# Four conditioned layers on eight cores: x and first weights issued by ScalarE, vectors made per sequence and spread by DMA, the last layer by tiles, bases on VectorE, a new order

## What was changed

- ScalarE issues the loads of x and of the first up weights. SP's order puts the other up weights and the first layer's down weights early; rows, attention weights and bases come later. The generator has three input buffers.
- alpha_a, alpha_f, alpha_f * out_b and the shift are computed once per sequence on 64 partitions (8 copies each), stored, and spread over all tokens by a transfer. Biases are turned and spread by a transfer too, with no products by ones.
- Base additions go from GpSimd to VectorE. The feed-forward output, the last layer's x and its products go by tiles, the fp32 high and low parts have eight places in place of four, and each engine has a new order.
- The Newton roots have one operation less; the last two tiles take a root of ScalarE with one correction.

```diff
@@ SP
-                load_x(0)
                 load_small()
                 load_gain()
-                load_x(1)
-                load_up_weights(0)
-                load_rows()
-                load_qkvo()
                 load_up_weights(1)
                 load_condition()
                 load_up_weights(2)
+                load_up_weights(3)
+                load_down0()
+                store_biases()
+                load_rows()
+                load_gen(0)
+                load_biases()
+                load_ff(0)
+                load_out()
+                store_vectors()
+                load_gen(1)
...
+                load_gen(3)
+                load_ff(1)
+                load_qkvo()
+                load_gen(4)
+                load_ff(2)
+                flush(0)
+                load_gen(5)
+                load_gen(6)
+                place_v(0)
...
+                load_gen(15)
+                flush(5)
+                load_base()
+                load_down()
                 flush(6)
                 flush(7)
                 load_up()
@@ ACT
+                load_x(0)
+                load_first_weights()
+                load_x(1)
@@ SP, new
+                def store_vectors():
+                    sp.wait_ge(seq_taken, 2)
+                    sp.wait_ge(half_taken, 1)
+                    sp.wait_ge(seq_made, 3)
+                    sp.dma_start(spread, seqv[:].rearrange("p v h d -> p (v h d)")).then_inc(vec_stored, 16)
+                def load_vectors(g):
+                    if g == 0:
+                        sp.wait_ge(vec_stored, 16)
+                    for t in range(2 * g, 2 * g + 2):
+                        copies = spread[span(t, 2 * COPIES)].unsqueeze(1).broadcast_to([2 * COPIES, NB, 4 * D])
+                        sp.dma_start(vec[:, t].rearrange("p v d -> p (v d)"), copies).then_inc(vec_in[g], 16)
@@ PE, products by token and by ones, and what stands in their place
-                def condition_by_token(v, g):
...
-                    for i in range(2):
-                        nc.tensor.matmul(r[g][:, span(i, D)], ctok[rows_, span(2 * g + i, P)], cW[rows_, (ALPHA_A, ALPHA_F, SHIFT3)[v]],
-                                         start=True, stop=True).then_inc(vec_psum, 1)
+                def sequence_vectors():
...
+                    for half in range(2):
+                        at = span(half, COND)
+                        nc.tensor.matmul(r[half][0:NB * COPIES, 0:P], cond_copies[at], cW[at, V_ALPHA_A], start=True, stop=True)
+                        nc.tensor.matmul(r[half][0:NB * COPIES, P:3 * P], cond_copies[at], cW[at, V_ALPHA_F:].rearrange("p v n -> p (v n)"),
+                                         start=True, stop=True).then_inc(seq_psum, 1)
@@ DVE, from POOL
+                def add_base_up(g):
+                    if g == 0:
+                        dve.wait_ge(wu_in, 32)
+                        dve.wait_ge(base_made, 4)
+                    nc.vector.tensor_tensor(wu[:, seqs(g)], wu[:, seqs(g)], over_second(base_in[:, 2], GB), ALU.add).then_inc(wu_ready, 1)
@@ PE, order of the second half, in part
+                generate(14)
+                feed_output(0,6,1)
                 gate_value(1,2)
+                feed_output(0,7,0)
+                feed_output(0,7,1)
+                generate(15)
                 gate_value(1,3)
                 gate_value(1,4)
                 gate_value(1,5)
+                turn_last(0)
+                feed_output(1,0,0)
...
+                feed_output(1,7,0)
+                keep_x(0,0)
+                feed_output(1,0,1)
...
+                turn_last(1)
+                feed_output(1,6,1)
+                feed_output(1,7,1)
+                up_last(0,0)
+                up_last(0,1)
+                turn_last(2)
                 down_last(1)
-                keep_x(1)
-                up_last(1)
+                down_last(2)
+                keep_x(1,0)
+                keep_x(1,1)
+                up_last(1,0)
+                up_last(1,1)
@@ DVE, end
+                leave_ff(1,0)
+                offset_x(1,0)
+                add_base_up(0)
+                add_base_up(1)
+                leave_ff(1,1)
                 statistics(0,0)
                 statistics(0,1)
                 center(0,0)
                 center(0,1)
+                offset_x(1,1)
+                last_root()
                 statistics(1,0)
                 statistics(1,1)
+                last_variance(0)
                 center(1,0)
+                finish(0,0)
+                root_of_sqrt(0)
...
```

More of the change, by code:

```diff
@@ L235, in nth, with ff_bank @@
             return kind * GROUPS + g
+        def ff_bank(g, i):
+            return score[:, 3 if g and not i else 2, span(i, D)]
         def seqs(g):
@@ L250, in _, with load_small, load_gain, store_biases @@
             def _(sp):
-                def load_x(g):
-                    sp.dma_start(xT_in[g][:], xT[g]).then_inc(x_in[g], 16)
+                def load_small():
+                    sp.dma_start(sm[:], small).then_inc(small_in, 16)
+                def load_gain():
+                    sp.dma_start(cW[:, SCALE0], condW[:, SCALE0].rearrange("c (h n) -> h c n", h=HALVES)).then_inc(gw_in, 16)
+                def store_biases():
+                    sp.wait_ge(bias_taken, 1)
+                    sp.dma_start(biases.rearrange("v h p -> (v h) p"), bias_row[:]).then_inc(bias_out, 16)
+                def load_biases():
+                    sp.wait_ge(bias_out, 16)
+                    for n, to in enumerate((ob_row, bu_row)):
+                        sp.dma_start(to[:], biases[n].rearrange("h p -> (h p)").unsqueeze(0).broadcast_to([P, D])).then_inc(bias_in, 16)
                 def load_up_weights(i):
@@ L258, in load_ff @@
                     sp.dma_start(ff_raw[:, i], ffT[i]).then_inc(ff_in[i], 16)
[L260 to L264, removed]
                 def load_condition():
-                    sp.dma_start(cW[0:COND, GAMMA_A:], condW[:, GAMMA_A:]).then_inc(cw_in, 16)
-                    sp.dma_start(cW[COND:COND + 1, SHIFT3], rows[0:1, LIN_B]).then_inc(lin_in, 16)
+                    for half in range(HALVES):
+                        sp.dma_start(cW[span(half, COND), V_GAMMA_A:], condW[:, V_GAMMA_A:, span(half, P)]).then_inc(cw_in, 16)
                 def load_down0():
@@ L346, in _ @@
                 load_up_weights(2)
-                load_base()
[L348 to L378, removed]
+                load_up_weights(3)
[8 more added lines that the diff above has]
+                load_gen(1)
+                load_gen(2)
+                load_gen(3)
[7 more added lines that the diff above has]
+                place_v(0)
+                flush(1)
+                load_gen(7)
+                flush(2)
+                load_vectors(0)
+                load_gen(8)
+                load_ff(3)
+                place_v(1)
+                load_gen(9)
+                load_vectors(1)
+                load_gen(10)
+                flush(3)
+                load_gen(11)
+                load_gen(12)
+                flush(4)
+                load_gen(13)
+                load_gen(14)
+                load_gen(15)
+                flush(5)
+                load_base()
+                load_down()
                 flush(6)
-                load_down()
                 flush(7)
@@ L677, in relu, with take_x2T @@
-                def relu(g):
-                    act.wait_ge(down_ready, g + 1)
-                    if g:
-                        act.wait_ge(up_ready, 2 * g)
-                    nc.scalar.activation(narrow[:], r0[:, 0:GT], ACT.Relu, bias=bd).then_inc(relu_ready, 1)
-                take_x(0)
+                    nc.scalar.activation(f_hi[g][:, m], f_h[:, n % 2], ACT.Copy).then_inc(f_high, 1)
+                def take_x2T(u):
+                    act.wait_ge(last_turned, u + 1)
+                    if u == 0:
+                        act.wait_ge(y_ready, TILES)
+                    nc.scalar.activation(x2T[u][:].rearrange("p t n -> p (t n)"), turn_bank[u][:, 0:len(parts[u]) * D], ACT.Copy).then_inc(x2T_ready, 1)
@@ new lines, in relu, with first_sqrt, last_sqrt @@
+                def relu(u):
+                    act.wait_ge(down_ready, u + 1)
+                    nc.scalar.activation(narrow[u][:], down_bank[u][:, 0:len(parts[u]) * P], ACT.Relu, bias=bd).then_inc(relu_ready, 1)
+                def first_sqrt():
+                    act.wait_ge(set_dve, 1)
+                    nc.scalar.activation(spare[:], mean1[:, 0:1], ACT.Sqrt)
+                def last_sqrt(i):
+                    act.wait_ge(l_newton, ROOT_OPS + LAST_OPS * i + 1)
+                    nc.scalar.activation(l_root[:, 0, 2 + i:3 + i], l_root[:, 2, 2 + i:3 + i], ACT.Sqrt).then_inc(l_sqrt, 1)
@@ new lines, in _ @@
+                round_out(0)
+                gelu(1,2,0)
+                take_quantized(0,0,0)
+                round_ff(0)
+                quantize(0,1)
+                gelu(1,2,1)
```

(183 more changed lines are left out.)

562 lines of the change are left out of this document (260 added, 302 removed).

## The computation

```python
# layer 0: rmsnorm with scale cond @ norm_w.T + 1, gated gelu (1024), |max| quantized to 127 steps, ternary down weights
h = x * ((cond @ norm_w.T + 1)[:, None] * rsqrt(mean(x*x) + 1e-6))
val, gate = split(h @ up_w.T); h = val * gelu(gate)
x = act_quant(h) @ weight_quant(down_w).T + x
# layer 1: attention of 16 heads of 16, then swiglu
x = x + (t @ attn_alpha_w.T)[:, None] * attention(gamma_a * rmsnorm(x) + beta_a)
n = gamma_f * rmsnorm(x) + beta_f
x = x + (t @ ffn_alpha_w.T)[:, None] * (silu(n @ gate_w.T) * (n @ hidden_w.T) @ out_w.T + out_b)
# layer 2: a bottleneck of 128 whose weights are generated per sequence
Wd_b = Wd + 0.1 * (h_lang @ Wdd.T + bdd).reshape(B, 128, 256)
Wu_b = Wu + 0.1 * (h_lang @ Wdu.T + bdu).reshape(B, 256, 128)
x = x + relu(x @ Wd_b.T + bd) @ Wu_b.T + bu
# layer 3: layernorm, weight, bias, and tanh(cond @ lin_w.T + lin_b), then weight and bias again
```

## Baseline

| | before |
|---|---|
| runs, us | 178.05, 179.94, 180.91; median 179.94 |
| profiled execution: span of the slowest core, us | 178.8 (cores 171.0 to 178.8) |
| mean granted TensorE clock, core 7 | 0.930 |
| busy, us: PE / DVE / ACT / POOL | 144.7 / 93.1 / 80.9 / 46.1 |
| generator products (L1300) | 128 records, 17.0 us |
| generator loads | 16 of 1 MB, 7.7 us to landing, PE waits 2.4 us for them |
| stores of generated / loads of wd | 5.7 us / 7.3 us to landing |
| DMA | 31.50 MB, mean 176 GB/s |

### One profiled run, no edit

How to read it: one execution, slowest core, us unless ns; L and a number is a source line. 1 busy time by engine, 2 the same in 40 slices (tenths; PEclk the granted TensorE clock), 3 DMA queues, 4 the chain that set the end, 5 groups by cost and what they waited for, 6 DMA issues and landing times.

```text
span 178.8 us, 3196 instructions; the slowest of 8 cores (171.0 to 178.8 us)
## 1 busy us (share of the span) xinstructions
PE 144.7 (81%) x1236; PEld 111.5 (62%) x1236; DVE 93.1 (52%) x216; ACT 80.9 (45%) x158; POOL 46.1 (26%) x35
## 2 busy tenths in 40 slices
PE   0919499999799898998926998599699599999850
PEld 0707378668456473864906665397589499999520
DVE  1552651894554538442001376612989946332984
ACT  2241685654574796424970226637244115342110
POOL 0200080006350702000950003705916800020200
PEclk9996786999999999999996999969999969999995
DMA  3899999027966994999984288996470000000011
GB/s 93 224 286 217 371 309 322 20 35 172 269 215 242 321 301 147 359 262 325 299 266 152 42 309 290 352 296 161 106 157 4 0 0 4 0 0 0 4 59 59
DMA packets 11185, 31.50 MB, mean 176 GB/s; under 512 B 1313, under 2 KB 6114, under 8 KB 8738
## 3 DMA queue, kind: packets, MB, share of 16 engines
q1 hardware_dynamic: 11170, 31.30, 57.8%
HBM read 28.14 MB, written 2.62 MB: 172 GB/s over the span
## 4 chain that ended last, share of the span: by engine, by line
PE 40%; DMA 18%; DVE 14%; ACT 10%; issue 9%; SPq 6%; DVEq 0%; ACTq 0%
PE score L1202 9%; PE score L1203 8%; DMA up_raw<-in_upT 8%; PE score L1204 8%; DMA out_raw<-in_outT 6%; DMA ff_raw<-in_ffT 4%; PE gen_bank L1300 3%; PE r L1243 3%; SPq L296 3%; ACT h L592 2%; PE r L1505 2%; PE r L1423 2%; DVE f_lo L1037 2%; DVE tok L971 1%; SPq L306 1%
## 5 line engine op out<-in xcount | busy, mean ns | idle before, releaser
L1202 PE MATMUL score<-n_hi,ff_hi 128*128 128x256 f32 x64 | 19.8, 309 | 2.7 <-DVE f_h L1031 2.0
L1202 PE MATMUL score<-up_hi,n_hi 128*128 128x512 f32 x32 | 15.4, 481 | 7.7 <-DVE n_lo L929 3.7
L1203 PE MATMUL score<-n_lo,ff_hi 128*128 128x256 f32 x64 | 19.3, 301 | 0.0
L1204 PE MATMUL score<-n_hi,ff_lo 128*128 128x256 f32 x64 | 19.1, 299 | 0.0
L1300 PE MATMUL gen_bank<-gin,gen_cond 128*32 128x512 f32 x128 | 17.0, 604 | 2.4 <-DMA gin<-in_genW 2.4
L1037 DVE TENSOR_TENSOR f_lo<-f_h,f_hi 128x256 fp32r<-128x256 f32 x16 | 13.3, 847 | 10.3 <-ACT f_hi L668 10.3
L1202 PEld LDWEIGHTS score<-n_hi,ff_hi 128*128 128x128 f32 x64 | 13.3, 208 | 5.2 <-issue 3.4
L609 ACT ACTIVATE gout<-gen_bank 128x512 f32<-128x512 f32 x16 | 9.5, 595 | 14.0 <-PE gen_bank L1300 13.1
L1202 PEld LDWEIGHTS score<-up_hi,n_hi 128*128 128x128 f32 x32 | 7.0, 220 | 13.0 <-DVE n_lo L929 4.1
L936 DVE SCALAR_TENSOR_TENSOR h<-score,rstd,gel 128x256 f32<-128x256 f32 x16 | 7.4, 481 | 14.0 <-ACT gel L564 14.0
L1203 PE MATMUL score<-up_lo,n_hi 128*128 128x512 f32 x32 | 14.4, 449 | 0.0
(11 more groups left out here) (166 smaller groups left out, 333.1 us busy)
## 6 DMA issues: line engine op xcount, KB each, us to landing
gin<-in_genW SPq DMA_DIRECT2D x16, 1024.0 KB, 7.7
up_raw<-in_upT SPq DMA_DIRECT2D x4, 512.0 KB, 14.7
generated<-gout SPq DMA_DIRECT2D x32, 64.0 KB, 5.7
ff_raw<-in_ffT SPq DMA_DIRECT2D x4, 512.0 KB, 9.5
qkvo<-in_qkvoT SPq DMA_DIRECT2D x1, 1024.0 KB, 10.8
down_raw<-in_downT SPq DMA_DIRECT2D x1, 1024.0 KB, 21.0
out_raw<-in_outT SPq DMA_DIRECT2D x1, 1024.0 KB, 11.6
wd<-generated SPq DMA_DIRECT2D x2, 512.0 KB, 7.3
```

What stands on the lines that cost most here:

```text
L1202: nc.tensor.matmul(out_, w_hi, a_hi, start=start, stop=False, skip_group_check=quiet)
L1203: nc.tensor.matmul(out_, w_hi, a_lo, start=False, stop=False, skip_group_check=quiet)
L1204: return nc.tensor.matmul(out_, w_lo, a_hi, start=False, stop=stop, skip_group_check=quiet)
```

## Forecast, written ahead of the run

TensorE bounds most of the kernel. Gains of 6.7 (start), 5.2 (work), 3 and 1 (middle), 1.5 and 0.7 (end) sum to 18.1 us; less 4 given back, net 14: 179.9 - 14 = 166 us, range 160 to 174.

## Timing with the edit

Faster: a run takes 12.2% less time than it did.

| | before | after |
|---|---|---|
| median, us | 180.43 (4 runs) | 158.18 (4 runs) |
| ratio to before | | 0.878, 95% interval 0.867 to 0.889 |
| profiled execution, slowest core, us | 178.8 | 156.5 |
| PE / DVE / ACT / POOL busy, us | 144.7 / 93.1 / 80.9 / 46.1 | 129.8 / 87.5 / 77.3 / 26.9 |
| DMA | 31.50 MB, 176 GB/s | 34.24 MB, 219 GB/s |

In some runs the cores of one die are slower (171.95 us, one of the four runs after), and from here on times are of the other runs: 156.3 to 158.6 us after, median 157.8, against medians of 179.2 to 179.8 before on the three chips of the experiments.

What follows compares the result with a forecast made beforehand.

Steps and rivals of the forecast that it cites:

- 4 us given back: Cost set against the gains: four base additions of about 1.2 us each on VectorE, and a later last generator, 4 us.
- The wait of 2.7 us for the second chunk of up weights goes: Start: TensorE waits 2.7 us for this chunk's low part, behind rows and attention weights; sending these chunks first saves 2.7 us.
- The first large product comes 2 us earlier: Start: ScalarE issues x and the first chunk in parallel, so the first product comes 2 us earlier.
- 2 us from fewer products at the low clock: Start: after the pause 512-column products take 0.43 us until 30.6 us, then 0.23; fewer slow ones save 2 us.
- 5.2 us of work removed: TensorE: products by token fall from 5.9 to 1.5 us, condition vectors halve from 1.7 us; together 5.2 us.
- 3 us of the 4.8 us ahead of the first weighting, 1 of 2.4 for generator inputs: Middle: value transfers ahead of generator loads save 3 us of one wait; three generator buffers save 1 us of another.
- 1.5 us of the 2.1 us that output products wait for low parts: End: second-group output products wait 2.1 us for low parts; interleaving these by tile saves 1.5 us.
- 0.7 us at the end: VectorE's gapless work from 165.1 to 176.5 us: one addition to x goes ahead, one comes in, saving 0.7 us.
- The way named to the slower side: Last generated tile moves to near 150 us, its weights end near 169; with crowded queues, 184 us; slower had chance 0.03.

## Looking back

### Why the forecast had the side right and the size too small

The forecast was 166 us; it measured 158.2 (157.8 by the runs compared here). TensorE's path set the time, as the forecast said. The main cause of the gain is that this path became shorter ahead of the feed-forward layer: from the first large product to the first gate product, which opens that layer, it took 102.6 us before and 78.1 after, 24.5 less. By the two traces, 9.2 us of this are idle time of TensorE, 6.4 are products of the weight generator that moved behind that point, 4.8 are products that computed alpha and shift for every token, which products per sequence replace, and the last 4.1 are what the other products took less. Runs bear on all of these but the moved products.

- **Pauses for transfers.** In the kernel before, reordering just the attention weights and the first group's attention values took 5.2 us off (179.8 to 174.6) with no product removed. In the kernel after, putting the values back behind three loads cost 11.4 us, and the rows and attention weights ahead of the second chunk of up weights 6.0. These costs do not add up to the gain; each is the price of one change in an order without slack.
- **Slower products behind a pause.** The first 64 products that weight the attention values took 3.60 us behind a pause of 4.8 us before, 2.07 without a pause after, and 3.76 behind the pause of 12.3 us when the values were put back.
- **Work removed.** The products by token took 6.3 us before, and what replaces them 1.5. As dead work in front of the kernel after, they made the first stretch longer by their own duration, 10.5 us, and the time by 9.0.
- **Generator products moved.** Six of sixteen, 6.4 us, went from ahead of the first gate product to behind it, and the feed-forward stretch that took them in grew by 2.1 us only (by the median of the cores 1.1). It had room: PE was idle there for 4.3 us before and 1.8 after. That is read from the two traces; no run moved these products alone.

The change in each part of the time of the slowest core, in us:

| part | forecast | traces |
|---|---|---|
| start to the first large product | -2 | +1.6 |
| to the first query projection | -9.9 | -15.7 |
| to the first gate product | -4 | -8.8 |
| feed-forward layer, with the 4 us given back | +2.5 | +2.1 |
| VectorE's last chain | -0.7 | -1.5 |

Step by step:

- *The wait of 2.7 us for the second chunk of up weights goes:* right.
- *The first large product comes 2 us earlier:* wrong. It came 1.6 us later, at 14.9 us, since PE waited 5.8 us for the 64 KB of the first layer's gain. With ScalarE's issues given back to SP it came later still, at 16.8, and the time was 156.8, no worse. The DMA page of the Trainium skill ("DMA: Bandwidth & Descriptors", Issuing engines are not separate DMA queues) says that all issuing engines share the same 16 DMA engines, so a second issuer saves issue time only. The time of the whole agrees with it. The first chunk of up weights alone does not: it was issued 1.7 us earlier by ScalarE, but landed 6.2 us earlier (7.5 against 13.7), and the measurement decides.
- *2 us from fewer products at the low clock:* about right. PE's busy time in the first stretch fell by 11.3 us; 4.8 are the products by token and 4.2 four generator products, which leaves 2.3. Some 23 of its 512-column products ran at the low rate of 0.43 us before, and 13 after; at the high rate each starts 0.2 us sooner.
- *5.2 us of work removed:* 4.8 measured for the products by token, where the forecast had 4.4. The other 0.8 did not come: the condition vectors were to halve, and went from 1.8 to 1.7 us.
- *3 us of the 4.8 us ahead of the first weighting, 1 of 2.4 for generator inputs:* too small. PE idle in the stretch that ends with that wait fell from 5.5 to 0.1 us, and the first part of the weighting behind it took 1.5 less. A wait was priced without the slower products behind it. The third buffer holds more than its 1 us: with two the kernel after took 168.8.
- *1.5 us of the 2.1 us that output products wait for low parts:* the wait is gone. What stood behind it in the kernel before is shown further down.
- *0.7 us at the end:* measured 1.5, and VectorE's chain still sets it. Right in kind.
- *4 us given back, for adding the bases of the generated weights on VectorE and for the later last generator product:* **this is the step that failed.** It counted both moves as costs only. The forecast put nothing for the 6.4 us that the moved generator products take off the part ahead of the first gate product. Freed from the last stores, the late load of generated weights brought nothing, 159.2 us against 157.8, so the late end cost nothing that can be measured. And the base additions had cost VectorE more while they were on GpSimd:

```profile
136.42 3.53 DVE L1037 TENSOR_TENSOR f_lo<-f_h,f_hi 128x256 fp32r<-128x256 f32 x2
137.09 5.08 POOL L442 TENSOR_TENSOR wu<-wu,base_in 128x1024 f32<-128x1024 f32 x2
143.11 0.39 PE L1202 MATMUL score<-out_hi,f_hi 128*128 128x256 f32 x1 [2.12 <-DVE f_lo L1037]
```

These are lines of the kernel before. Two subtractions of VectorE that take 0.42 us each at other times took 3.53 us together while GpSimd added bases. An operation on 128x512 behind them took 1.80 us, where the one before it, of the same size, took 0.67, and TensorE's wait of 2.1 us ends with the subtraction after that. On VectorE an addition takes 1.22 us, on GpSimd 2.5. That this relief, and not the new order, ended the wait is not shown: no run put the additions back.

In the table the feed-forward layer comes out near the forecast by luck, since what relieved it was not forecast either. The distance of 8 us between forecast and measurement is made of the 6.4 us of moved products, of 4.2 us more by which the two parts ahead of the first gate product fell, most of it waits and the slower products behind them, of 1.2 us in the two last parts, and of 3.6 us the other way for the first large product.

The way named to the slower side, that the last generated weights arrive too late, was half there: they landed at 142 us, just before their use at 143, with stores at 3.7 us and the load at 7.2. TensorE waited 1.4 us for them on the slowest core and on no other.

### What to carry to other kernels

When an order is changed, cut both traces at the same events and count what moved over each cut: work that leaves a full stage for one with gaps is a gain, not only a later arrival. Price a wait of the matmul engine with the slower products that follow it, and expect one queue in fixed order to pass a blocked buffer on to everything behind. Before an addition that moves from one engine to another is counted as a cost, look at what the other engines' instructions took while it ran. In an order without slack, undoing one transfer can cost half of what the whole change brought; such costs must not be added up.

### What the runs showed of the hardware

- TensorE stayed at its low rate through 10.6 us of gapless products on 64 of the 128 rows. In the run with twelve float32 products of 64x256 put in front, they took 0.88 us each, and 512-column products behind them still took 0.43 us until 35.7 us, 19 us after the first; in the kernel after the rate rose at 23.7 us, 8.8 us after the first. In the kernel before, four such products that began at 23.5 us took 0.55 us each. The page of the run grants the full clock all the same, so the low level at the start is read from the durations:

```profile
PEclk9999999999999999999999999999999999999996
```

- 512-column products of fp32r that follow each other without a pause start every 0.43 us or every 0.23 us. The Trainium skill ("TensorE: Matmul & The Clock Gate", Back-to-back issue gap) has, for a single product, N over 1.2 GHz, or N over 2.4 GHz and 2.5 ns. The first agrees; by the second it would be 0.216 us, where these traces show 0.23, and the measurement decides.
- There is a third spacing. In the run with x and the first weights issued by SP, six of the eight cores show 0.26 to 0.27 us between 33 and 36 us, with a granted clock of 0.81, and the other two 0.23 us with 1.00.
- VectorE's subtraction of 128x256 fp32 took 0.42 us alone and some 1.7 us while GpSimd added or subtracted two tensors (kernel before, 124 to 130 and 136 to 140 us).
- The gain's 64 KB landed 3.3 us after issue when loaded onto 64 partitions (kernel before), and 10.1 us after it when loaded in two halves onto 128 (kernel after), or 8.9 us with SP issuing the same loads ahead of it as before. The second issuer is thus not the reason; whether the shape alone is, no run tells, as the loads behind it differ too.
